# Fixed expert blocks with rows scattered to token order, and last-stage biases by matmul

## The diff under test

The first 8 of the 23 blocks are fixed: block e holds the first 128 rows of expert e, fetched by a plain transfer from SP, with weights at fixed addresses. The other 15 are as before, their fetches issued ahead on GpSimd. Each row carries two more numbers, its place in token order and its token's best expert, so a row has 258 numbers; from them DVE works out where each result row goes (`goals`), and GpSimd scatters the block's results to token order by one indirect transfer after each block. After the last block four plain transfers bring the rows back. The DRAM area is filled from a small SBUF tile by 16 transfers of 258-number rows in place of one copy of weights. In the last stage the biases are split into three bf16 pieces (on DVE, between blocks) and added by one more matmul for each 512 columns, with the row's scale, also split in three by four small GpSimd operations; silu reads PSUM, DVE does the product and ACT both rounding passes. The loops of this stage are unrolled.

```diff
+            sp.wait_ge(pool_m, POOL_M[("blank",)])
+            for e in range(E):
+                sp.dma_start(x_rows[e * CAP:e * CAP + P, :], blank[:, e % 3, :]).then_inc(ld_rows, 16)
+                sp.dma_start(x_rows[e * CAP + P:e * CAP + CAP, :].rearrange("(a p) d -> p a d", p=P),
+                             blank[:, 0:1, :].to_broadcast([P, NT - 1, DX])).then_inc(ld_rows, 16)
             sp.wait_ge(act_m, ACT_M[("bc",)])
-            sp.dma_start(bc_all, bc_s[:]).then_inc(bc_out, 16)
+            sp.dma_start(bc_all, bc_s).then_inc(bc_out, 16)
...
-            for n in range(NBLK):
-                sp.wait_ge(e_ys, n + 1)
-                sp.dma_start(y_rows[n * P:n * P + P, :], y_blk[:, n % 3, :]).then_inc(e_stored[n % 3], 16)
+            sp.wait_ge(e_scattered, 2 * NT * 16)
+            for e in range(E):
+                if e >= 3:
+                    sp.wait_ge(e_xT, e - 2)
+                    sp.wait_ge(e_goal, e - 2)
+                sp.dma_start(x_rows_s[:, e % 3, :], x_rows[e * CAP:e * CAP + P, :]).then_inc(e_first[e % 3], 16)
+            for i in range(3):
+                sp.wait_ge(e_stored[i], (NBLK - i + 2) // 3 * 16)
+            y_all = y_rows[0:2 * T, :].rearrange("(p n) d -> p (n d)", p=P)
+            for i in range(NT // 2):
+                sp.dma_start(y_tok[:, 2 * i:2 * i + 2, :, :].rearrange("p t k d -> p (t k d)"), y_all[:, 4 * D * i:4 * D * i + 4 * D])\
+                    .then_inc(e_back[i], 16)
...
+            def put_back(n):
+                pool.wait_ge(e_goal, n + 1)
+                pool.wait_ge(e_ys, n + 1)
+                pool.indirect_dma_start(y_rows, bass.IndirectOffsetOnAxis(ap=goal[:, n:n + 1], axis=0),
+                                        y_blk[:, n % 3, :], None).then_inc(e_stored[n % 3], 16)
...
             for n in range(NBLK):
-                if n >= 3:
-                    pool.wait_ge(e_xT, n - 2)
-                pool.indirect_dma_start(x_rows_s[:, n % 3, :], None, x_rows,
-                                        bass.IndirectOffsetOnAxis(ap=index[:, n:n + 1], axis=0)).then_inc(e_rows[n % 3], 16)
-            for t in range(NT):
-                for k in range(2):
-                    pool.indirect_dma_start(y_tok[:, k, t, :], None, y_rows,
-                                            bass.IndirectOffsetOnAxis(ap=back[:, k, t:t + 1], axis=0)).then_inc(e_back[t], 16)
-            def tile(n, k):
-                pool.wait_ge(f_val, n + 1)
-                pool.tensor_tensor(val_f[:, k, :], val_f[:, k, :], bias_s[:, 1, :], ALU.add).then_inc(f_biased, 1)
-                pool.wait_ge(f_biased, n + 1)
-                pool.wait_ge(f_silu, n + 1)
-                pool.tensor_tensor(hid_f[:, k, :], gate_f[:, k, :], val_f[:, k, :], ALU.mult).then_inc(f_hid, 1)
+                if E <= n + 3 < NBLK:
+                    fetch(n + 3)
+                put_back(n)
+            def pieces(n, k):
+                scale, rest = g_x[:, k, 2:3], rest_x[:, k:k + 1]
+                pool.wait_ge(f_xscale, n + 1)
+                high = xq[:, k, D:D + 96].rearrange("p (g c) -> p g c", c=32)
+                pool.tensor_copy(high[:, :, 0], scale.to_broadcast([P, 3])).then_inc(f_piece, 1)
...
+            for n in range(NT):
+                pieces(n, n % 2)
+                pool.wait_ge(f_norm, n + 1)
+                pool.tensor_tensor(x_tok[:, n, :], x_tok[:, n, :], bias_o[:], ALU.add).then_inc(f_base, 1)
...
-                act.activation(val_f[:, k, :], ps[:, 2:4, :].rearrange("p c t -> p (c t)"), ACT.Copy, scale=g_x[:, k, 4:5])\
-                act.activation(gate_f[:, k, :], gate_f[:, k, :], ACT.Silu).then_inc(f_silu, 1)
+                act.activation(gate_f[:, k, :], ps[:, 0:2, :].rearrange("p c t -> p (c t)"), ACT.Silu, scale=g_x[:, k, 3:4])\
...
+                act.wait_ge(f_hround, n + 1)
+                act.activation(hq[:, k, :], hid_r[:, k, :], ACT.Identity, bias=round_s[:, 1:2]).then_inc(f_hq, 1)
...
+                    last = mm(bank(2 * i + c), xqT[0:96, k, KD, :], bias_q[0:96, i, c * 512:c * 512 + 512], False, True)
...
+            for n in range(NT):                       # TensorE
+                k = n % 2
+                if n + 1 < NT:
+                    turn_x(n + 1, 1 - k)
+                if n:
+                    turn_hidden(n - 1, 1 - k)
+                if n + 1 < NT:
+                    widen(n + 1, 1 - k, 0, f_silu)
+                if n:
+                    narrow(n - 1, 1 - k)
+                if n + 1 < NT:
+                    widen(n + 1, 1 - k, 1, f_hid)
...
+            silu(0, 0)                                # ACT
+            for n in range(NT):
+                k = n % 2
+                if n + 1 < NT:
+                    turned_x(n + 1, 1 - k)
+                if n:
+                    turned_hidden(n - 1, 1 - k)
+                if n + 1 < NT:
+                    silu(n + 1, 1 - k)
+                round_hidden(n, k)
...
+                dve.scalar_tensor_tensor(out=hid_f[:, k, :], in0=ps[:, 2:4, :].rearrange("p c t -> p (c t)"), scalar=g_x[:, k, 4:5],
+                                         in1=gate_f[:, k, :], op0=ALU.mult, op1=ALU.mult).then_inc(f_hid, 1)
...
+            for n in range(NT):                       # DVE
+                k = n % 2
+                hidden_product(n, k)
+                scale_hidden(n, k)
+                if n + 2 < NT:
+                    quantise_x(n + 2, k)
+                if n:
+                    add_y(n - 1, 1 - k)
```

More of the change, by code:

```diff
@@ L57 @@
 NBLK = 2 * T // P + E - 1
+NDYN = NBLK - E
 CAP = T
+DX = D + 2
 H1_BANK, H3_BANK, XT_BANK, HT_BANK, Y_BANK = 0, 1, 2, 3, (4, 5)
@@ L87 @@
                ("hot", 0), ("hot", 1), ("chosen",), ("gap",), ("sum",), ("first",), ("second",),
-               ("place",), ("placed",), ("slot",), ("count",), ("full",), ("before",), ("begin",),
+               ("best",), ("place",), ("placed",), ("slot",), ("count",), ("full",), ("before",), ("begin",),
                ("from",), ("until",), ("inside",), ("origin",), ("limit",), ("row",), ("row_in",), ("lim_in",), ("exp_in",),
-               ("row_sum",), ("lim_sum",), ("expert",), ("index",), ("begin128",), ("goal",), ("goaled",), ("back",))
+               ("row_sum",), ("lim_sum",), ("used",), ("expert_f",), ("expert",), ("index",), ("over",), ("out",), ("spare",))
 DVE_T = counts(*[(n, i) for i in (0, 1) for n in ("stats", "mean", "var", "rstd", "x_hat")], ("x", 0), ("x", 1),
@@ L95 @@
 PE_T = counts(("x3T", 0), ("x", 0), ("x", 1), ("x3T", 1), ("x", 2), ("x", 3))
-POOL_M = counts(("pads",), ("decay",), ("ones",), ("ones_b",), ("tables",), ("norm1",), ("less", 0), ("less", 1))
+POOL_M = counts(("pads",), ("decay",), ("ones",), ("ones_b",), ("tables",), ("blank",), ("norm1",), ("less", 0), ("less", 1))
 def program(nc, x, ctxT, w_inT, xprojT, dt_wT, cols, wq, wk, wv, wo, gate_w, experts, wqk1,
@@ L236, in program @@
         slot = sb("slot", [P, 2, NT], U32, stack=moe)
-        back = sb("back", [P, 2, NT], U32, stack=moe)
         count = sb("count", [P, E], stack=moe)
-        full = sb("full", [P, E, NT], stack=moe)
-        before = sb("before", [P, E, NT], stack=moe)
+        full = sb("full", [P, E, NT - 1], stack=moe)
+        before = sb("before", [P, E, NT - 1], stack=moe)
         begin = sb("begin", [P, E], stack=moe)
-        begin128 = sb("begin128", [P, E], stack=moe)
         origin = sb("origin", [P, E], stack=moe)
         limit = sb("limit", [P, E], stack=moe)
[L245 to L254, removed]
+        since = sb("since", [P, NDYN, E], stack=moe)
+        until = sb("until", [P, NDYN, E], stack=moe)
+        inside = sb("inside", [P, NDYN, E], stack=moe)
+        row_in = sb("row_in", [P, NDYN, E], stack=moe)
+        lim_in = sb("lim_in", [P, NDYN, E], stack=moe)
+        exp_in = sb("exp_in", [P, NDYN, E], stack=moe)
+        row_tot = sb("row_tot", [P, NDYN], stack=moe)
+        lim_tot = sb("lim_tot", [P, NDYN], stack=moe)
+        used = sb("used", [P, NDYN], stack=moe)
+        over = sb("over", [P, NDYN], stack=moe)
+        spare = sb("spare", [P, NDYN], stack=moe)
+        block_f = sb("block_f", [P, NDYN], stack=moe)
+        block_e = sb("block_e", [P, NDYN], U32, stack=moe)
+        index = sb("index", [P, NDYN], U32, stack=moe)
+        choice = sb("choice", [P, NBLK], stack=moe)
+        goal = sb("goal", [P, NBLK], U32, stack=moe)
         moe.close()
-        y_tok = w_all[:, 6:8, :].rearrange("p e n -> p (e n)")[:, 0:2 * NT * D].rearrange("p (k t d) -> p k t d", k=2, t=NT)
+        y_tok = w_all[:, 6:8, :].rearrange("p e n -> p (e n)")[:, 0:2 * NT * D].rearrange("p (t k d) -> p t k d", k=2, t=NT)
         fin = ExitStack()
@@ L305, in program @@
         e_stored = [sem(f"e_stored{i}") for i in range(3)]
-        e_back = [sem(f"e_back{t}") for t in range(NT)]
+        e_back = [sem(f"e_back{i}") for i in range(NT // 2)]
+        e_choice, e_goal = sem("e_choice"), sem("e_goal")
+        e_first = [sem(f"e_first{i}") for i in range(3)]
```

(195 more changed lines are left out.)

145 lines of the change are left out of this document (64 added, 81 removed).

## What the kernel has to compute

```python
def moe(x, gate_w, w1, w3, w2):            # 1024 tokens, 8 experts, F = 512, the best 2 of each token
    logits = xt @ gate_w
    topv, topi = jax.lax.top_k(logits, TOPK)
    probs = jax.nn.softmax(topv, axis=-1)
    ...
    for e in range(E):
        h = jax.nn.silu(xt @ w1[e]) * (xt @ w3[e])
        out = out + w[:, e:e + 1] * (h @ w2[e])

def bit_linear(x, w, b):
    gamma_x = jnp.clip(jnp.max(jnp.abs(x), axis=-1, keepdims=True), 1e-05, None)
    scale_x = 127.0 / gamma_x
    x_dq = jnp.clip(jnp.round(x * scale_x), -128.0, 127.0) / scale_x
    ...
    return jnp.einsum('bsd,hd->bsh', x_ste, w_ste) + b

gate = silu(bit_linear(x, gate_w, gate_b))   # 256 -> 1024
val = bit_linear(x, val_w, val_b)
out = bit_linear(gate * val, out_w, out_b)   # 1024 -> 256, added to x
```

## Baseline

| | |
|---|---|
| time, median of 3 runs | 747.11 us |
| the profiled execution's own time, and its span | 748.46 us, 746.7 us |
| busy share of the span: PE, DVE, ACT, POOL | 76%, 61%, 38%, 41% |
| 626 to 653 us of the span: PE, DVE, POOL busy | 5.34, 9.05, 15.34 us |
| 670 to 729 us: PE, DVE, ACT, POOL busy; granted TensorE clock | 34.74, 55.48, 30.72, 38.71 us; 0.65 |
| the chain that ended last, all of it: PE, issue, DVE, POOL | 33%, 24%, 24%, 14% |

### Profiler output for the unedited kernel

How to read it: one execution, slowest core, us unless ns; L and a number is a source line. 1 busy time by engine, 2 the same in 40 slices (tenths; PEclk the granted TensorE clock), 3 DMA queues, 4 the chain that set the end, 5 groups by cost and what they waited for, 6 DMA issues and landing times.

```text
span 746.7 us, 8277 instructions
## 1 busy us (share of the span) xinstructions
PE 567.6 (76%) x2581; PEld 374.9 (50%) x2581; DVE 456.8 (61%) x782; ACT 284.4 (38%) x603; POOL 303.7 (41%) x233
## 2 busy tenths in 40 slices
PE   6757676662799999999999983079999995154674
PEld 3232222222677887888788863046666663141332
DVE  4899999999757666856765515001121111499995
ACT  4763333363256046225523641023332332024554
POOL 1136667664355244425434402821111101606573
PEclk9867999995999999999999995579999999595676
DMA  8981221242100010010000393211111111300000
GB/s 314 346 259 67 84 79 62 84 141 102 68 1 1 1 57 0 0 56 0 0 0 1 151 417 136 84 42 50 42 43 45 50 34 36 99 0 1 1 29 28
DMA packets 14684, 56.23 MB, mean 75 GB/s; under 512 B 2744, under 2 KB 6592, under 8 KB 11456
## 3 DMA queue, kind: packets, MB, share of 16 engines
q1 hardware_dynamic: 12016, 48.66, 17.9%
q0 software_dynamic: 2640, 7.21, 3.3%
HBM read 49.57 MB, written 14.68 MB: 86 GB/s over the span
## 4 chain that ended last, share of the span: by engine, by line
PE 33%; issue 24%; DVE 24%; POOL 14%; ACT 3%; DMA 1%; DVEq 1%; POOLq 0%; SPq 0%; ACTq 0%
PE ps L757 30%; POOL probs L436 5%; DVE state L1250 5%; POOL qT L429 4%; POOL x_rows L465 2%; POOL w_all L481 2%; DVE x_n L1609 1%; PE ps L1053 1%; DVE gate_f L1630 1%; DVE g_h L1596 1%; DVE drive L1179 1%; DVE stats L1154 1%; DVE var L1161 1%; POOL kT L429 1%; DVE z L1214 1%
## 5 line engine op out<-in xcount | busy, mean ns | idle before, releaser
L757 PE MATMUL ps<-weighed,ident_s 128*128 128x512 f32 x128 | 65.7, 641 | 33.3 <-POOL weighed L410 30.0
L757 PE MATMUL ps<-w_all,x_blk 128*128 x184 | 85.8, 611 | 0.8 <-ACT x_blk L678 0.8
L410 POOL TENSOR_TENSOR weighed<-state,c_row 128x1024 f32<-128x1024 f32 x30 | 70.0, 2353 | 38.2 <-PE ps L757 25.1
L436 POOL TENSOR_TENSOR probs<-probs,row_inv 128x256 f32<-128x256 f32 x64 | 52.5, 841 | 76.2 <-DVE row_inv L1335 76.2
L1559 DVE TENSOR_TENSOR hid_m<-gate_a,ps 128x512 f32<-128x512 f32 x23 | 15.8, 688 | 109.0 <-PE ps L757 109.0
L1250 DVE TENSOR_TENSOR_SCAN state<-decay,ps 128x1024 f32<-128x1024 f32 x32 | 71.3, 2271 | 0.0
L560 ACT ACTIVATE decay<-delta,A_neg 128x1020 f32<-128x1020 f32 x32 | 36.7, 1146 | 72.4 <-DVE state L1250 69.0
L610 ACT ACTIVATE probs<-ps,neg_max 128x256 f32<-128x256 f32 (+1 forms) x128 | 51.9, 422 | 26.7 <-DVE neg_max L1330 26.6
L429 POOL TENSOR_TENSOR qT<-rope_a,rope_b 128x512 f32<-128x512 f32 x32 | 40.8, 1275 | 48.3 <-DVE rope_b L1321 48.3
L473 POOL DMA_INDIRECT x_rows_s<-x_rows,index x23 | 21.8, 947 | 94.6 <-PE ps L1020 93.8
L757 PE MATMUL ps<-kT,qT 128*128 128x128 f32 (+1 forms) x256 | 57.9, 350 | 2.2 <-POOL qT L429 2.2
(11 more groups left out here) (263 smaller groups left out, 1269.5 us busy)
## 6 DMA issues: line engine op xcount, KB each, us to landing
w_all<-in_experts SPq DMA_DIRECT2D x8, 1536.0 KB, 12.2
x_rows<-in_experts SPq DMA_DIRECT2D x1, 8192.0 KB, 41.2
c_row<-bc_all SPq DMA_DIRECT2D x16, 512.0 KB, 3.6
y_rows<-y_blk SPq DMA_DIRECT2D x23, 128.0 KB, 1.7
wq_s<-in_wq SPq DMA_DIRECT2D x1, 2048.0 KB, 10.5
l_raw<-in_gate1T SPq DMA_DIRECT2D x2, 1024.0 KB, 12.3
wo_s<-in_wo SPq DMA_DIRECT2D x1, 2048.0 KB, 7.6
x_tok<-in_x SPq DMA_DIRECT2D x1, 1024.0 KB, 4.9
```

Source lines behind the costliest of these rows:

```text
L410: pool.tensor_tensor(weighed[:, h, :], state[:, 2 * k + h, :], c_row[:, k, :], ALU.mult)\
L436: last = pool.tensor_tensor(part, part, row_inv[:, p % 2, 2 * q:2 * q + 2].unsqueeze(2).to_broadcast([P, 2, hi - lo]), ALU.mult)
L757: return pe.matmul(dst, lhsT, rhs, start=start, stop=stop, skip_group_check=True)
```

## On the chip

Change in run time: -4.1%.

The change makes the kernel 4.1% faster: the median falls from 747.84 to 718.45 us (715.08 to 719.78), a ratio of 0.959 (0.953 to 0.964). The profiled execution took 715.08 us over a span of 713.2 us, the fastest of the four; before it was 748.46 us over 746.7 us. So the two traces differ by 33.5 us, some 4 us more than the medians, and the time to the first scatter of rows alone lay between 462.1 and 466.2 us in three traces of kernels that are the same up to there.

The account below looks back on a forecast made before the run. It took TensorE to bound the expert loop and a circle through ACT and TensorE the last stage's tiles. Gathers, tiles, block start and fill summed as 747 - 7 - 13 - 1 + 2 = 728 us, range 716 to 742.

Parts of the forecast that it names:

- the right mechanism for the time before: Last stage: DVE nearly full, 55.5 of 59 us, about 8.7 us a tile, partly waiting beside GpSimd's long operations.
- what it held to be the limit afterwards: Last stage after the change: two roundings, turn, gate matmuls and silu limit each tile, 6 to 7.4 us.
- the time of a tile: Last stage: 6.8 us a tile instead of about 8.7, about 13 us less over seven tiles.
- The circle: Last stage, through ACT and TensorE: two roundings, turn, gate matmuls, silu; 6 to 7.4 us by the clock.
- DVE's work had been put at 6.1 us: Last stage: DVE's own work is about 6.1 us a tile once GpSimd's long operations are gone.
- the drain of the last tile: End of the last stage: the last tile's drain stays near 14 us, so no gain.
- The gathers: After the last block: scatter and four loads, about 7 us, replace 16 gathers; worth 7 us, not 17.
- The start of the expert blocks: Expert loop: its start gains about 1 us; the loop stays bound by TensorE at 5.82 us a block.
- The fill: DRAM area's fill before the scan: rows of 1032 bytes, the scan's loads queue behind it; 2 us loss allowed.
- The slower case of the prediction: Fill: short rows double its 29 us, scan starts 28 us later, 756 us; slower by over 1% given 0.07.

## Afterwards

### Why the prediction was right, and which of its terms were mis-sized

**The last stage is the main cause: 23 us of the gain.** With only the last stage changed, the kernel took 726.13 us against 749.75 before. The prediction named the right mechanism for the time before, DVE as the full engine that waits beside GpSimd's long operations; what it held to be the limit afterwards did not come out, as told below. The trace of the kernel before shows one such wait, on DVE's and on GpSimd's timeline (start, length in us):

```profile
709.67 2.52 DVE L1609 TENSOR_SCALAR x_n<-x_tok,mv,rstd 128x256 f32 x1
```

```profile
709.69 2.35 POOL L490 TENSOR_TENSOR hid_f<-gate_f,val_f 128x1024 f32<-128x1024 f32 x1 [4.26 <-ACT gate_f L717]
```

An operation of 0.40 us lasts 2.52 us, until GpSimd's product ends. Summed over the stage, the four operations of this kind (x_n, the two of the input's rounding, the two-number scale) were busy 28.5 us before and 10.3 us after: 18.2 us were waiting. That it is cause and not company was shown by putting one long GpSimd addition, of use to nobody, beside x_n in the kernel after: x_n went from 0.40 to 2.54 us in six tiles, the stage took 13.4 us longer, and the kernel went from 718.45 to 733.66 us. Unrolling the loops of the kernel before, alone, gained nothing (752.06 us against 749.75).

The Trainium skill's page "SBUF — State Buffer", section "Who interferes with whom", says that DVE and GpSimd share one pair of SBUF ports as an exclusive lock, that tensor_scalar can be among the DVE operations that need it, and that an operation with at most one SBUF input outside the two-port modes does not contend. By that rule the traces agree: tensor_scalar between SBUF tiles waited, while DVE's gate operation, with one input from PSUM, took 1.27 to 1.28 us with or without GpSimd at work. Here it runs in the kernel before, with GpSimd busy from its start to its end:

```profile
722.83 1.27 DVE L1630 SCALAR_TENSOR_TENSOR gate_f<-ps,g_x,bias_s 128x1024 f32<-128x1024 f32 x1
```

```profile
722.02 2.71 POOL L487 TENSOR_TENSOR val_f<-val_f,bias_s 128x1024 f32<-128x1024 f32 x1 [1.31 <-ACT val_f L712]
```

DVE's search for the largest of a hidden row, with one input in SBUF, also kept its 1.20 to 1.21 us beside GpSimd. Which of two operations waits cannot be read from their recorded starts: x_n at 709.67 is recorded 0.02 us ahead of GpSimd's product, and it was x_n that waited.

**The step that was mis-sized: the time of a tile.** The prediction put it at 6.8 us, by a circle through ACT's two roundings, TensorE's turn and gate matmuls, and silu; the first to the eighth tile took 38.5 us, 5.5 us each, so this term was -19.9 us and not -13. Its base was off too: the seven tiles took 58.4 us before, 8.3 us each and not 8.7, so that 6.8 us a tile would have been worth 10.8 us.

The circle takes less than the 6 to 7.4 us that it was given. Two lines of the chain after show ACT's silu of one tile and of the next, while ACT was still ahead of DVE, 5.4 us apart:

```profile
665.56 1.11 ACT gate_f L762
...
671.00 1.12 ACT gate_f L762
```

DVE's own operations take 5.6 us a tile: on the chain from one product to the next (679.41 to 685.02) stand only they. So DVE sets the pace, by little: from the first to the eighth product it waits 1.3 us for TensorE. With the second rounding put back on DVE a tile took 6.2 us, though ACT was spared that operation. DVE's work had been put at 6.1 us, before the circle took its place in the sum; that is about what a tile takes with this rounding still on DVE. The circle was priced partly with TensorE at 0.65 of its clock, as before; with TensorE busy 31.9 of 39.8 us, in place of 34.6 of 58.5, the granted clock was 0.92 (both are means over stretches with the two levels, 1.2 and 2.4 GHz), and the record of one widening matmul was 0.41 in place of 0.53 us on average.

**A second mis-sized term: the drain of the last tile,** taken as unchanged, near 14 us. From the eighth tile's first DVE operation to the end it fell from 17.9 to 12.3 us; counted from the start of its product, from 14.5 to 12.3. GpSimd's two operations of that tile stood ahead of its search for the largest:

```profile
729.75 2.35 POOL L487 TENSOR_TENSOR val_f<-val_f,bias_s 128x1024 f32<-128x1024 f32 x1 [0.64 <-ACT val_f L712]
732.18 2.34 POOL L490 TENSOR_TENSOR hid_f<-gate_f,val_f 128x1024 f32<-128x1024 f32 x1
```

From the gate to the end of this product 5.7 us passed (728.8 to 734.5); now the DVE product alone, 1.28 us, starts the stretch. That is 4.4 of the 5.6 us.

**A loss that was not in the sum: 2.3 us ahead of the first product.** It waits for ACT's first silu, and that silu stands behind a table load on ACT (`ACT_TABLE_LOAD`, on silu's own line):

```profile
662.48 1.28 DVE L1699 SCALAR_TENSOR_TENSOR hid_f<-ps,g_x,gate_f 128x1024 f32<-128x1024 f32 x1 [2.35 <-ACT gate_f L762]
```

```profile
659.93 1.28 ACT L762 ACT_TABLE_LOAD   x1
```

Before, the same load (1.28 us at 671.45) ran while DVE was busy with the gate and the next input, so it cost nothing there.

**The gathers: as predicted.** The prediction said that 16 gathers of 24 us would go, but only 7 us of it show, since DVE had done the first half's sums and normalisation under them. From the last block's result to the second attention add 31.2 us became 24.2. The first rows were back 7.2 us after the last block's result (DVE's first sum starts at 632.35), where 7 had been estimated. From there to the end of the second normalisation (647.0) it took 14.6 us for an estimated 16; then 1.25 us went into DVE's wait for TensorE's attention product, which the prediction had not in its chain.

**The start of the expert blocks: 1 us predicted, 5.3 us measured** in these two traces. The prediction gave no reason for its 1 us and had not priced what stood in GpSimd's queue, on whose timeline before the first fetch (L473) comes behind an addition of 4.51 us:

```profile
480.29 4.51 POOL L467 TENSOR_TENSOR x_tok<-x_tok,x_hat 128x2048 f32<-128x2048 f32 x1
484.96 0.99 POOL L473 DMA_INDIRECT x_rows_s<-x_rows,index  x1 [0.16 <-issue]
```

The plain load from SP does not stand behind it. In the chain after, it leaves as soon as the rows have landed:

```profile
481.46 2.51 DMA x_rows<-xt,slot
483.99 2.01 DMA x_rows_s<-x_rows
```

That is 3.6 us from the first scatter to the first turn of rows (27.6 to 24.0 us; 27.5 to 27.8 in all three traces with the indirect fetch, 24.0 to 24.4 in all three with the plain load). The rest is mostly the first block's matmuls, 6.64 against 5.11 us; the traces of the kernel with the added GpSimd operation and of the one with the rounding on DVE show 5.88 and 6.25 us for them, so that part is not steady.

**The fill: 2 us allowed, 2.0 measured to the first scatter in these two traces,** but not by the way that was given. The fear was the transport of 1032-byte rows. SP's own timeline after shows the issues; L364 stores the first 128 rows of an area (129 KB), L365 the other seven eighths (903 KB):

```profile
11.22 0.49 SPq L364 DMA_DIRECT2D x_rows<-blank  x1
11.76 0.98 SPq L365 DMA_DIRECT2D x_rows<-blank  x1
12.78 8.54 SPq L364 DMA_DIRECT2D x_rows<-blank  x1
21.37 1.32 SPq L365 DMA_DIRECT2D x_rows<-blank  x1
22.73 3.04 SPq L364 DMA_DIRECT2D x_rows<-blank  x1
...
44.87 3.51 SPq L368 DMA_DIRECT2D bc_all<-b_row  x1
```

A large store holds SP for 0.50 to 1.32 us. The small one issued right behind it holds SP for about 3 us (2.65 to 3.22, and 8.54 the first time), where the first small one, with no large one ahead, took 0.49 us. So the 16 issues hold SP until 44.8 us, and the small store that the scan needs is issued at 44.87 us where it was issued at 31.14 before. It lands 10.0 us later, against 21.0 before, at 54.9 in place of 52.1 us. The rows fit an issue that waits for room behind the large store; this was not tried. The three traces with this fill show the first scatter at 462.1 to 466.2 us, the three with the old one at 460.1 to 463.2, so the 2.0 us is one pair of a spread. The slower case of the prediction, a fill twice as long, did not come.

The sum: +2.0 - 5.3 - 7.0 + 2.3 - 19.9 - 5.6 = -33.5 us between the two traces. The total came out inside the range of 716 to 742, at 718.45 us for a predicted 728, but near its lower end, and the fastest execution (715.08) lies below it. No term had the wrong sign; three were too small, the tile by 6.9, the drain by 5.6 and the start of the blocks by 4.3 us, and the loss of 2.3 us that was not in the sum hid a little of that.

### What to carry to other kernels

Where one engine is full, look at the same operation in all its lengths: a 0.3 us operation that sometimes takes 2.3 us, and ends with an operation of another engine, is probably waiting for it; taking that other operation away was worth about the sum of the waits here (18.2 us of waits, 19.9 us off the seven tiles), though the other engine itself was far from full. When such waits go, price the stage anew by the full engine's own bare operations, and check a circle through the other engines at the clock they will then have. An engine's queue of issues counts as well: a transfer behind a long addition waits for it, though nothing in the data says so.

### What was not expected of the hardware

- DVE's operation on two numbers for each partition (g_x from gam, 128x2) waited beside GpSimd as the large ones did: 0.22 us alone, 1.14 us on average in the kernel before with its loops unrolled. The scalings of one number for each partition kept their 0.15 us, also where GpSimd's product ran beside them (674.23 us before).
- SP was held about 3 us by the issue of a small store (129 KB) right behind one of 903 KB in rows of 1032 bytes, though the same small store took 0.49 us with no large one ahead, and the large ones 0.50 to 1.32 us. One copy of 8192 KB before had held SP 0.60 us, and the small store issued 20 us behind it 0.34 us.
